# A four-layer graph network on one core: edge loads as 112 + 15 + 1 partitions, and inverse roots in two parts from a ScalarE seed

**Trace summary.** The page is one execution under the profiler, slowest core; times in us unless marked ns, Lnnn a source line. Parts: engine busy times, 40 slices in busy tenths (PEclk is TensorE's granted clock), DMA queues, the critical chain, the costliest instruction groups (busy, mean ns, idle before and its releaser), DMA issues. The chain is left out here.

```text
span 4848.5 us, 77182 instructions
## 1 busy us (share of the span) xinstructions
PE 3264.2 (67%) x17572; PEld 2667.8 (55%) x17572; DVE 2991.6 (62%) x13412; ACT 2211.5 (46%) x4711; POOL 2819.5 (58%) x2373
## 2 busy tenths in 40 slices
PE   0433333356666377776999998889995566656699
PEld 0433333345555255554666666579994445545599
DVE  1666666667676488885665555556665555555477
ACT  0322222234333266765544444456663333333598
POOL 2577777768888422223777777600005777777543
PEclk9766666656556599998999999989997666666799
DMA  6444444446666655552667777667762333333587
GB/s 248 90 92 91 91 88 91 91 103 146 147 145 149 177 174 173 177 176 91 143 148 149 150 151 152 131 204 217 217 205 47 46 45 45 45 45 45 144 274 236
DMA packets 434315, 652.02 MB, mean 134 GB/s; under 512 B 68752, under 2 KB 223270, under 8 KB 432783
## 3 DMA queue, kind: packets, MB, share of 16 engines
q1 hardware_dynamic: 275966, 468.85, 29.5%
q0 software_dynamic: 156800, 154.58, 22.6%
q10 hardware_dynamic: 1296, 26.16, 1.3%
HBM read 364.71 MB, written 284.62 MB: 134 GB/s over the span
## 5 line engine op out<-in xcount | busy, mean ns | idle before, releaser
L652 POOL DMA_INDIRECT sums<-edges_total,edges_scatter_to x784 | 1240.6, 1582 | 292.8 <-issue 229.6
L637 POOL DMA_INDIRECT edges_rows<-x,edges_index x784 | 752.9, 960 | 785.8 <-DVE edges_index L666 548.4
L146 DVE BATCH_NORM_STATS2 edges_stats<-edges_rows 128x6 f32<-128x128 f32 x1176 | 267.2, 282 | 808.5 <-DMA edges_rows<-x,edges_index 554.4
L814 PE MATMUL edges_p_tail<-edges_msg,edges_equal 128*128 128x256 f32 (+1 forms) x1960 | 446.4, 402 | 296.7 <-DVE edges_equal L796 227.7
L196 ACT ACTIVATE edges_rows<-edges_rows,edges_shift,edges_rstd 128x128 f32<-128x128 f32 x1176 | 468.0, 480 | 330.6 <-DVE edges_shift L182 209.8
L814 PEld LDWEIGHTS edges_p_tail<-edges_msg,edges_equal 128*128 128x128 f32 x1960 | 391.3, 256 | 401.9 <-DVE edges_equal L796 287.6
L637 POOL DMA_INDIRECT edges_rows<-in_x,edges_index x392 | 375.0, 957 | 232.4 <-DVE edges_index L666 113.8
L814 PE MATMUL edges_p_tot<-edges_msg,edges_equal 128*128 128x129 f32 (+1 forms) x1960 | 410.6, 399 | 9.9 <-DVE edges_equal L796 6.3
L943 PE MATMUL edges_p_turned<-ident,edges_rows 128*128 128x128 f32 x196 | 54.1, 431 | 534.4 <-ACT edges_rows L196 534.4
L814 PEld LDWEIGHTS edges_p_tot<-edges_msg,edges_equal 128*128 128x128 f32 x1960 | 398.3, 312 | 21.1 <-issue 17.0
L1728 POOL TENSOR_TENSOR nodes_base<-nodes_x,c 128x512 f32<-128x512 f32 x98 | 124.5, 1271 | 464.4 <-DVE nodes_x L1783 464.4
(11 more groups left out here) (269 smaller groups left out, 8466.7 us busy)
## 6 DMA issues: line engine op xcount, KB each, us to landing
sums<-zeros SPq DMA_DIRECT2D x192, 264.0 KB
nodes_t<-sums SPq DMA_DIRECT2D x196, 258.0 KB, 2.8
x<-nodes_done SPq DMA_DIRECT2D x196, 256.0 KB, 2.9
nodes_x<-x SPq DMA_DIRECT2D x196, 256.0 KB, 3.1
nodes_t<-sums SPq DMA_DIRECT2D x98, 512.0 KB, 3.6
sums<-zeros ACTq DMA_DIRECT2D x9, 2838.0 KB, 41.9
sums<-zeros SPq DMA_DIRECT2D x192, 133.0 KB
sums<-zeros SPq DMA_DIRECT2D x192, 132.0 KB
```

The source lines that it names most:

```text
L146: ins = dve.bn_stats(stats[:, k, :], x)
L637: pool.indirect_dma_start(rows[:, b, j, :], None, of[:, :], bass.IndirectOffsetOnAxis(ap=index[:, b, j:j + 1], axis=0)).then_inc(s.gathere ...
L652: pool.indirect_dma_start(table[:, :], bass.IndirectOffsetOnAxis(ap=s.to[:, b, j:j + 1], axis=0), s.total[:, b, j, :], None, compute_op=AL ...
L814: ins = pe.matmul(to(j), pairs(s.equal[:, b % 2, :], k)[:, j * P:(j + 1) * P], messages(k), start=(k == j), stop=(k == J - 1))
```

**Old kernel.**

| | before |
|---|---|
| time, median of 3 runs | 4848.71 us (4848.23 to 4850.59) |
| the profiled execution's own time | 4850.21 us |
| its span in the profile | 4848.5 us |
| mean granted TensorE clock | 0.803 |
| PE busy | 3264.2 us, 67% |
| DVE busy | 2991.6 us, 62% |
| POOL busy | 2819.5 us, 58% |
| ACT busy | 2211.5 us, 46% |
| `nodes1` from 1700 to 2100 us: PE, DVE, ACT busy | 307.30, 326.87, 281.74 us of 400 |
| the same: clock, DMA share, GB/s, groups | 0.93, 0.55, 177, 68 |

**Computes.**

```python
h = relu(layernorm(x))                      # mean and variance over the 128 features, eps 1e-5
x = x + elu(segment_sum(alpha * (h @ W.T)[dst], src) / rowsum)      # layer 0: edges0
h = relu(layernorm(x))                      # the norm in the first node stage, nodes1
e = (edge_attr_16 @ We1 + be1) @ We2 + be2
pooled = segment_sum(relu(e + h[src]), dst)                         # layer 1: edges1
h = (1 + eps) * h + pooled                                          # layer 1: nodes1, from here on
x = x + bn(relu(bn(h @ Wm1 + bm1)) @ Wm2 + bm2)
# layers 2 (uses edge_weight1) and 3 follow: edges2, nodes2, edges3, nodes3
```

**Patch.** Each edge array is loaded in three transfers of 112, 15 and 1 partitions, where there were two of 127 and 1. In `nodes1` the last addition (`finish`) has lag 9 and stands ahead of `scale_sums` and `mix`, where it had lag 8 and stood between `moment` and `roots`; the store's lag goes from 9 to 10. `roots` is split: `variances` (lag 1, last in the turn) ends at the variance, ScalarE computes exp(-0.5 ln v) as a seed (`seeds`, lag 2, behind `hidden`), and `roots` (lag 2, behind `add_pos`) makes one Newton step from it. The ScalarE table set of the stage is another one.

```diff
+EVEN_P = FULL_P // 16 * 16
...
+def of_edges(to, of, width):
+    row = ET * width
+    parts = [(0, EVEN_P, row), (EVEN_P, FULL_P, row), (FULL_P, FULL_P + 1, REST * width)]
+    return [(to[lo:hi, 0:n], of[lo * row:lo * row + (hi - lo) * n].rearrange("(p t) -> p t", t=n))
+            for lo, hi, n in parts]
...
     for to, of in ((raw[0], a["src"]), (raw[1], a["dst"])):
-        first_loads += [(to[0:FULL_P, :], of[0:FULL_P * ET].rearrange("(p t) -> p t", t=ET)),
-                        (to[FULL_P:FULL_P + 1, 0:REST], of[FULL_P * ET:E].rearrange("(p t) -> p t", p=1))]
+        first_loads += of_edges(to, of, 1)
...
-    q.graph_loads = [
...
+    q.graph_loads = of_edges(g.ew, ew, 1) + of_edges(g.ef, ef.rearrange("e d -> (e d)"), 16)
...
-                pipeline(sp, NODE_GROUPS, [(1, reload), (7, reload_t1), (9, store)], NR, loops)
+                pipeline(sp, NODE_GROUPS, [(1, reload), (7, reload_t1), (10, store)], NR, loops)
...
-                inv_chain, root_chain = Chain(inv_steps, 2), Chain(root_steps, 6 + RSQRT_STEPS)
+                inv_chain, var_chain, root_chain = Chain(inv_steps, 2), Chain(var_steps, 4), Chain(root_steps, 3)
...
+                def variances(i, b):
...
+                    dve.wait_ge(counted, NR * i + b + 1)
+                    dve.memset(spot, 0.0)
+                    var_chain.begin()
+                    var_chain.done(dve.tensor_tensor(d, of(1), of(4), ALU.subtract))
+                    var_chain.done(dve.tensor_tensor(v, of(2), of(5), ALU.add))
+                    dve.tensor_tensor(m, of(1), of(4), ALU.add)
+                    var_chain.wait(dve, batch)
+                    var_chain.done(dve.scalar_tensor_tensor(out=d, in0=d, scalar=D / 4.0, in1=d, op0=ALU.mult,
+                                                            op1=ALU.mult))
+                    var_chain.wait(dve, batch)
+                    var_chain.done(dve.tensor_tensor(v, v, d, ALU.add))
+                    var_chain.wait(dve, batch)
+                    var_chain.end()
+                    dve.tensor_scalar(v, v, 1.0 / D, LN_EPS, ALU.mult, ALU.add).then_inc(var_ready, 1)
...
                 def roots(i, b):
...
+                    dve.wait_ge(seeded, batch + 1)
                     if later(i, b, NR):
                         dve.wait_ge(normed, NR * (i - 1) + b + 1)
...
+                    root_chain.done(dve.scalar_tensor_tensor(out=w, in0=y, scalar=-0.5, in1=v, op0=ALU.mult,
+                                                             op1=ALU.mult))
                     root_chain.wait(dve, batch)
+                    root_chain.done(dve.tensor_tensor(w, w, y, ALU.mult))
                     root_chain.wait(dve, batch)
+                    root_chain.done(dve.scalar_tensor_tensor(out=r, in0=w, scalar=1.5, in1=y, op0=ALU.add,
+                                                             op1=ALU.mult))
                     root_chain.wait(dve, batch)
+                    root_chain.end()
+                    dve.scalar_tensor_tensor(out=t, in0=m, scalar=-0.5, in1=r, op0=ALU.mult,
                                              op1=ALU.mult).then_inc(shift_ready, n)
...
-                pipeline(dve, NODE_GROUPS, [(1 - QUAD, inverse_ahead), (0, inverse_last), (0, scale_sums), (6, mix),
-                                            (0, add_pos), (1, add_exp), (1, moment), (8, finish), (1, roots)],
+                pipeline(dve, NODE_GROUPS, [(1 - QUAD, inverse_ahead), (0, inverse_last), (9, finish), (0, scale_sums),
+                                            (6, mix), (0, add_pos), (2, roots), (1, add_exp), (1, moment),
+                                            (1, variances)],
                          NR, loops)
...
-                act.preload_act_table_set("exp_and_others")
+                act.preload_act_table_set("natural_log_exp_and_others")
+
+                def seeds(i, b):
...
+                    act.wait_ge(var_ready, batch + 1)
+                    act.activation(log[:, 0:n * J], var[:, half, 0:n * J], ACT.Ln).then_inc(log_ready, 1)
+                    act.wait_ge(log_ready, batch + 1)
+                    if later(i, b, QUAD):
+                        act.wait_ge(root_steps, 3 * batch)
+                    act.activation(seed[:, 0:n * J], log[:, 0:n * J], ACT.Exp, scale=-0.5).then_inc(seeded, 1)
...
-                pipeline(act, NODE_GROUPS, [(7, hidden), (0, exps), (6, copy), (5, norm)], NR, loops)
+                pipeline(act, NODE_GROUPS, [(7, hidden), (2, seeds), (0, exps), (6, copy), (5, norm)], NR, loops)
```

More of the change, by code:

```diff
@@ L1657, in nodes1 @@
         diff = sb("mean_diff", [P, QUAD * J])
-        both = sb("mean_sum", [P, QUAD * J])
-        var = sb("var", [P, QUAD * J])
+        both = sb("mean_sum", [P, NR // QUAD, QUAD * J])
+        var = sb("var", [P, NR // QUAD, QUAD * J])
+        log = sb("log_var", [P, QUAD * J])
+        seed = sb("root_seed", [P, QUAD * J])
         tmp = sb("root_tmp", [P, QUAD * J])
@@ L1667, in nodes1 @@
         p_turned, p_map, p_out = ps("p_turned", 1), ps("p_map", 4), ps("p_out", 2)
-        (base_ready, inv_steps, u_ready, exp_ready, pos_ready, x1_ready, counted, root_steps, shift_ready, normed, mixed,
+        (base_ready, inv_steps, u_ready, exp_ready, pos_ready, x1_ready, counted, var_steps, var_ready, log_ready, seeded, root_steps,
+         shift_ready, normed, mixed,
          h_turned, h_copied, mapped, mid_ready, projected, out_ready) = (
@@ L1671, in nodes1 @@
                 "base_ready", "inv_steps", "u_ready", "exp_ready", "pos_ready", "x1_ready", "moments_counted",
-                "root_steps", "shift_ready", "normed", "mixed", "h_turned", "h_copied", "mapped", "mid_ready",
-                "projected", "out_ready"))
+                "var_steps", "var_ready", "log_ready", "seeded", "root_steps", "shift_ready", "normed", "mixed",
+                "h_turned", "h_copied", "mapped", "mid_ready", "projected", "out_ready"))
         loaded = [sem(f"x_t0_loaded{b}") for b in range(NR)]
@@ L1791, in moment, with quad @@
                     ins.then_inc(counted, 1)
-                def roots(i, b):
+                def quad(i, b):
                     last = isinstance(i, int) and NR * i + b == NODE_GROUPS - 1
                     if b % QUAD != QUAD - 1 and not last:
-                        return
+                        return None
                     lo = b // QUAD * QUAD
                     n = b + 1 - lo
-                    batch = (NR // QUAD) * i + b // QUAD
-                    at = slice(0, n * J)
+                    half = lo // QUAD
+                    return lo, n, (NR // QUAD) * i + half, (var[:, half, 0:n * J], both[:, half, 0:n * J])
@@ L1804, in of @@
+                def variances(i, b):
+                    found = quad(i, b)
+                    if found is None:
+                        return
+                    lo, n, batch, (v, m) = found
+                    d = diff[:, 0:n * J]
                     def of(k):
                         return stats[:, lo:lo + n, :, k].rearrange("p g j -> p (g j)")
-                    r, t = (w[:, lo:lo + n, :].rearrange("p g j -> p (g j)") for w in (rstd, shift))
                     dve.wait_ge(counted, NR * i + b + 1)
@@ L1808, in roots @@
                     dve.memset(spot, 0.0)
-                    root_chain.begin()
+                    var_chain.begin()
[5 more added lines that the diff above has]
+                                                            op1=ALU.mult))
@@ new lines, in variances, with roots @@
+                    var_chain.wait(dve, batch)
[3 more added lines that the diff above has]
+                    dve.tensor_scalar(v, v, 1.0 / D, LN_EPS, ALU.mult, ALU.add).then_inc(var_ready, 1)
+                def roots(i, b):
+                    found = quad(i, b)
+                    if found is None:
+                        return
+                    lo, n, batch, (v, m) = found
+                    r, t = (w[:, lo:lo + n, :].rearrange("p g j -> p (g j)") for w in (rstd, shift))
+                    y, w = seed[:, 0:n * J], tmp[:, 0:n * J]
+                    dve.wait_ge(seeded, batch + 1)
@@ L1810, in roots @@
                     if later(i, b, NR):
                         dve.wait_ge(normed, NR * (i - 1) + b + 1)
-                    root_chain.done(dve.tensor_tensor(diff[:, at], of(1), of(4), ALU.subtract))
-                    root_chain.done(dve.tensor_tensor(var[:, at], of(2), of(5), ALU.add))
-                    root_chain.done(dve.tensor_tensor(both[:, at], of(1), of(4), ALU.add))
+                    root_chain.begin()
+                    root_chain.done(dve.scalar_tensor_tensor(out=w, in0=y, scalar=-0.5, in1=v, op0=ALU.mult,
+                                                             op1=ALU.mult))
@@ L1815, in roots @@
                     root_chain.wait(dve, batch)
-                    root_chain.done(dve.scalar_tensor_tensor(out=diff[:, at], in0=diff[:, at], scalar=D / 4.0,
```

(17 more changed lines are left out.)

**Forecast.** It took the write behind the one-engine load to bound the start, and VectorE's roots, with TensorE running dry, to lengthen `nodes1`. 4848.7 - 72 - 103 = 4673.7 us; forecast 4674 us, range 4630 to 4730 us.

**Outcome.** Change in run time: -3.6%.

| | before | after |
|---|---|---|
| time, median | 4849.50 us (4 runs, 4848.23 to 4850.59) | 4677.65 us (4 runs, 4673.46 to 4678.10) |
| span of the profiled execution | 4848.5 us | 4671.7 us |
| ratio after to before, 95% interval | | 0.9644 (0.9627 to 0.966) |

The account below looks back on a forecast made before the run.

Parts of the forecast that it names:

- The start, forecast as 72 us off: At the start, with 112 partitions the load spreads over all DMA engines and drains beside the zeros: 72 us less.
- The first step: At the start, the 127-partition transfer runs on one engine with the `x_src` write queued behind it; ScalarE waits 120.55 us.
- The second step: At the start, GpSimd's stop of 93.96 us shrinks to some 10 to 35 us, as the zeros still slow the write.
- The third: In the edge stage, the start's gain stays, because GpSimd paces that stage afterwards.
- `nodes1`, forecast as 103 us off: In `nodes1`, 4.2 us saved per four turns, times 24.5, is 103 us.
- The ordinary turn: In `nodes1`, the loop from addition to mix to product to addition stays at 4.54 us.
- its two counts: In `nodes1`, four turns at 19.5 us: 4.6 us less than 24.1, or 4.0 less than 23.5 by the mean turn.
- The short roots: In `nodes1`, the shortened roots on VectorE cost 0.9 us, partly inside the 0.48 us waits.
- the variances: In `nodes1`, by instruction spacing of 0.21 us, they cost VectorE about 1.0 us.
- TensorE restarts at half clock: In `nodes1` before the change, the roots hold VectorE for 3.51 us while TensorE runs dry, then restarts at half clock.
- One step of the reasoning was idle: In `nodes1`, the product runs under the variances, whose cost falls partly inside the 0.48 us waits at the last addition.
- The forecast's way to a slower kernel: In `nodes1`, ScalarE reloads tables twice a turn at 1.28 us each; turn 6.8 us, kernel 4865 us; chance of slower 0.03.

**Why the prediction was right.**

**The measured outcome** is a time 172 us lower (4849.50 to 4677.65 us). Its main causes are two. First, the load of 1.6 MB of edge features no longer sits on a single DMA engine with the write of the gathered rows (`x_src`) queued behind it: with the edge loads alone changed the kernel was 75.65 us faster, and with 113 partitions in place of 112, a prime again, it lost 66 us of that. Second, the chain of dependent small instructions on VectorE in `nodes1` is shorter and cut in two, so that TensorE waits less: all of the change in `nodes1` is worth 97.6 us. The seed (3 dependent instructions in place of 11) is 57 us of it, measured by a kernel without the seed. The other 40.7 us are the split of the roots and the moves within the turn, measured as the difference between that kernel and the one with the edge loads alone; the later place of the last addition has hardly a part in them (2.4 us by the medians, not clear of the spread). From 1700 to 2000 us TensorE's longest wait for its input fell from 4.1 us to 1.2, and its granted clock rose from 0.93 to 1.00. How much the shorter waits gave and how much the clock, no run separates.

**The start, forecast as 72 us off.** The first step was that a load of 127 partitions runs on one engine and holds up a write queued behind it. It held. The share of 0.13 that the forecast read as "little more than two of sixteen" still held the end of the zeros that are written over the table; from 84 to 100 us it was 0.07, one of sixteen. Kernels with 111, 112 and 113 partitions in the large transfer had their first scatter at 108.9, 97.5 and 162.6 us. With 113 the path was in part another one: the issue behind the large transfer held SyncE for some 54 us, and the first gather came 55 us late. The Trainium skill, "DMA: Bandwidth & Descriptors", section "Why a DMA increments its semaphore by 16 and not by 1", names 127 partitions as a case of one engine; these counts agree with its rule. The second step was that GpSimd keeps a stop of 10 to 35 us. It kept 7.63 and 19.45 us. The third, that the gain stays, held too: the last gather of the first edge stage came 71.9 us earlier. That this is because GpSimd paces the stage, as the forecast says, fits but was not tested. What the forecast did not separate is that about 9 us of it come from the three small arrays of 97 KB.

**`nodes1`, forecast as 103 us off.** The ordinary turn was to stay at 4.54 us and did (from 1801.46 to 1806.00 us, between the starts of two scalings). Four turns were to take 19.5 us; they took 19.8 in the rows shown and 19.4 in the mean of the stage, where they had taken 24.1 and 23.3. So the gain of four turns was 3.9 us in the mean, where the forecast took 4.2 between its two counts, and the end of the pipeline gave 6 us more, which it did not count: the stage became 100.4 us shorter in the profiles. The short roots were put at 0.9 us and took 0.90; the variances were put at about 1.0 us and took 1.35. That TensorE restarts at half clock behind the roots was read from rows that show VectorE alone; TensorE's own rows bear it out (granted clock 0.51 from 1914 to 1917 us). ScalarE had the room that the forecast gave it: it was busy for 344 of 400 us.

**One step of the reasoning was idle.** The prediction counted on the variances' running under the wait for the product, which the addition's new place allows. The trace shows it (in the turns with the variances the addition waits no more), but with the addition put back the kernel took 4680.08 us, 2.4 us more, within the spread of the runs. The variances' first instruction grows from 0.18 to 0.54 us in the new order, and the first instruction of the inverses from a mean of 0.19 to 0.63 us, so the hidden time was paid again.

**The forecast's way to a slower kernel** was a table set that lacks a function, with reloads in each turn. The stage had one table load of 1.28 us, as before. The Trainium skill, "ScalarE: Activation LUTs", section "Table sets: the hidden batching unit", says that the set used here holds both the exponential and the logarithm; the trace agrees, with no load between the two.

**What to carry to other kernels.**

Look at the number of partitions of every large load: a prime such as 127 or 113 put 1.4 to 1.6 MB on one DMA engine, and the harm was not the load itself, which was first read at 1011 us, but the small write queued behind it, for which ScalarE waited 120.55 us (and with 113 also the issues behind it, which held SyncE for 54 us). Cut such a load so that its large part is a multiple of 16. In a pipeline that goes round between two engines, price a chain of small dependent instructions by the idle time that it gives the matrix engine and by the slower matmuls behind it, not by its own length alone; here 1.7 us of instructions cost 2.5 us for each batch of roots.

**What the runs showed of the hardware.**

- A transfer of 112, 111 and 113 partitions behaved as one on sixteen, three and one DMA engines: behind the zeros the DMA share was 0.18 with 111 (84 to 88 us), 0.07 with 113 (120 to 130 us) and 0.07 with 127 (84 to 100 us). The lone engine's tail and all else moved 33 GB/s from 120 to 140 us before the change.
- Issues behind a transfer on one engine were held: the first two issues of the features took 54.01 us with 113 partitions, nearly all of it the second, and the first issue of the `x_src` write took 49.31 us with 127. In the kernel where only the features were cut at 112, all three of their issues took 1.11 us. That the lone engine's queue was full is the likely reading; no run shows the queue.
- TensorE's granted clock was 0.51 for 3 us behind an idle time of 3.91 us before the change, and sixteen matmuls that took 1.95 us in other turns took 3.16 us. In the kernel without the seed an idle time of 2.38 us came ahead of the same matmuls at 2.92 us.
- A small VectorE instruction straight behind the moments (`BATCH_NORM_STATS2`) took 0.36 to 0.47 us longer than elsewhere: the first of the variances 0.54 us against 0.18 us behind the addition, the first of the inverses 0.64 against 0.17 us. The inverses' instruction reads nothing that the moments write. The kernel after and the one without the seed show it in nearly all their turns of this kind (medians 0.53 and 0.64 us), but no run isolated it, and its cause is open.
